# Linear attention beside a feed-forward block: y's heads rotated over partition blocks and banks, a second bank for the keys' transposes, and new orders

**Profile.** One profiled execution on the slowest core, in us unless ns is written; L12 is line 12 of the kernel. 1 busy time (PEld: TensorE's weight loads), 2 busy tenths in 40 slices (PEclk: granted clock), 3 DMA queues, 4 the chain that ended last, 5 costly groups with the idle time before them and its releaser, 6 DMA issues.

```text
span 130.3 us, 2969 instructions; the slowest of 8 cores (127.0 to 130.3 us)
## 1 busy us (share of the span) xinstructions
PE 120.5 (93%) x1228; PEld 79.7 (61%) x1228; DVE 91.3 (70%) x189; ACT 64.1 (49%) x107; POOL 4.7 (4%) x14
## 2 busy tenths in 40 slices
PE   6938899999999999999859999999999999999991
PEld 2414676667765688667435575866684567847491
DVE  1699859996999399845389969989971560642433
ACT  4038958747651450566199957549830530103030
POOL 1336000000000000000000000000000000000000
PEclk9999999999999999999999999999999999999999
DMA  2999899989899950009899950000000000201102
GB/s 84 191 209 343 292 332 277 268 197 400 348 201 177 382 210 5 0 14 257 255 372 321 317 239 14 0 5 3 0 5 5 0 0 5 81 36 44 68 18 81
DMA packets 6781, 19.73 MB, mean 151 GB/s; under 512 B 1008, under 2 KB 1520, under 8 KB 6768
## 3 DMA queue, kind: packets, MB, share of 16 engines
q1 hardware_dynamic: 6480, 19.53, 49.3%
q10 hardware_dynamic: 288, 0.00, 0.1%
HBM read 18.49 MB, written 1.05 MB: 150 GB/s over the span
## 4 chain that ended last, share of the span: by engine, by line
PE 53%; DMA 30%; DVE 5%; ACT 4%; SPq 4%; issue 2%; ACTq 0%
DMA ring<-in_w_qkv 14%; DMA ring<-in_w_gating 10%; PE s_ps L704 8%; DMA ring<-in_w_proj 6%; PE gate_ps L617 6%; PE up_ps L690 5%; PE gate_ps L690 5%; PE up_ps L617 5%; PE s_ps L630 5%; PE y_ps L665 4%; PE s_ps L590 4%; PE y_ps L677 3%; DVE wl L468 3%; PE s_ps L605 2%; SPq L307 2%
## 5 line engine op out<-in xcount | busy, mean ns | idle before, releaser
L617 PE MATMUL gate_ps<-x,wg 128*128 128x512 fp8e4 x64 | 16.5, 381 | 0.0
L617 PE MATMUL up_ps<-x,wg 128*128 128x512 fp8e4 x64 | 16.4, 379 | 0.0
L496 DVE TENSOR_TENSOR st<-s_ps,mask 128x512 int32<-128x512 int32 x16 | 10.9, 685 | 6.0 <-PE y_ps L677 4.7
L394 ACT ACTIVATE act<-up 128x512 f16<-128x512 bf16 x16 | 9.9, 624 | 8.0 <-DVE up L538 8.0
L472 DVE TENSOR_SCALAR wg<-ring 128x1024 f16<-128x1024 f32 x16 | 10.9, 686 | 3.4 <-DMA ring<-in_w_gating 3.4
L385 ACT ACTIVATE gate<-gate_ps 128x512 bf16<-128x512 f32 x16 | 9.5, 593 | 4.0 <-PE gate_ps L617 3.9
L617 PEld LDWEIGHTS up_ps<-x,wg 128*128 128x128 f16 x64 | 6.2, 98 | 7.7 <-ACT up L385 0.6
L388 ACT ACTIVATE gate<-gate 128x512 bf16<-128x512 bf16 x16 | 10.1, 631 | 0.3
L385 ACT ACTIVATE up<-up_ps 128x512 bf16<-128x512 f32 x16 | 9.3, 584 | 0.0
L617 PEld LDWEIGHTS gate_ps<-x,wg 128*128 128x128 f16 x64 | 5.4, 98 | 6.1 <-issue 1.5
L571 PE MATMUL gate_ps<-zero 128*128 128x512 bf16 x24 | 7.8, 476 | 1.2 <-DVE zero L413 1.2
(11 more groups left out here) (123 smaller groups left out, 220.4 us busy)
## 6 DMA issues: line engine op xcount, KB each, us to landing
ring<-in_w_gating SPq DMA_DIRECT2D x16, 512.0 KB, 9.7
ring<-in_w_linear SPq DMA_DIRECT2D x8, 512.0 KB, 9.5
ring<-in_w_qkv SPq DMA_DIRECT2D x6, 512.0 KB, 9.2
xin<-in_x SPq DMA_DIRECT2D x4, 256.0 KB, 4.6
ring<-in_w_proj SPq DMA_DIRECT2D x2, 512.0 KB, 7.5
out<-res SPq DMA_DIRECT2D x3, 256.0 KB, 2.0
qdec<-in_qdec SPq DMA_DIRECT2D x1, 256.0 KB, 7.8
kdec<-in_kdec SPq DMA_DIRECT2D x1, 256.0 KB, 9.1
```

Of the source, the lines that this page charges most:

```text
L394: nc.scalar.activation(act8[:, n, :], up[:, n % GU_RING, :], ACT.Copy, scale=F8).then_inc(act_f16, 1)
L496: nc.vector.tensor_tensor(st[:, :, g, :].bitcast(I32), s_ps[:, :, g * CH:(g + 1) * CH].bitcast(I32), mask[:, :].rearrange("p (b i) -> p b ...
L617: ins = nc.tensor.matmul(ps[:, :], wg8[:, n, i, kb, :], x8[:, :, kb, :], start=kb == 0, stop=kb == KB - 1)
```

**Old kernel.**

- time, median of 3 runs: 132.85 us (132.82 to 147.44)
- the profiled execution, time: 132.13 us
- the profiled execution, span of the slowest core: 130.3 us
- spans of the 8 cores: 127.0 to 130.3 us
- TensorE busy: 120.5 us (93%)
- VectorE busy: 91.3 us (70%)
- ScalarE busy: 64.1 us (49%)
- 16 DMA engines, HBM read: 18.49 MB

**Task.**

```python
def _L0_attn_ref(x, w_qkv, w_proj, theta):      # 16 heads of e = 32, chunks of 128 tokens
    q, k, v = jnp.split(x @ w_qkv.T, 3, axis=-1)            # each (8, 16 heads, 512, 32)
    q, k = _lrpe(q, theta), _lrpe(k, theta)                 # [x cos(th), x sin(th)]: 64 wide
    def step(state, inp):                                   # over the 4 chunks
        qi, ki, vi = inp
        scores = jnp.einsum('bhid,bhjd->bhij', qi, ki) * diag_decay
        o = jnp.einsum('bhij,bhjv->bhiv', scores, vi) + jnp.einsum('bhid,bhdv->bhiv', qi * q_decay, state)
        state = block_decay * state + jnp.einsum('bhjd,bhjv->bhdv', ki * k_decay, vi)
        return (state, o)
    ...
    return y @ w_proj.T

def _L0_ffn_ref(x, w_gating, w_linear):                     # hidden 2048, operands in float8 e4m3
    activations = jax.nn.gelu(_qdot(x, w_gating[0])) * _qdot(x, w_gating[1])
    return _qdot(activations, w_linear)

xn = _layernorm(x, axis=-1)
x = x + _L0_attn_ref(xn, ...) * _silu(_L0_ffn_ref(xn, ...))
```

**Modification.**

`y_ps` is no longer where y is made. Head (g, h) of `new` and `old` now goes to partition block (h + g) % 4 of bank g of `s_ps`, into the first 128 columns, and `w_proj` is rolled on the host to match. `old` runs its parts outside and its groups inside. The keys' transposes alternate between `kv_ps` and `y_ps`. A score now waits for the low part of y of the chunk before, in place of the mask step, and projections 1 to 3 wait for the last of y. The orders of all engines but GpSimd are new. The diff, its orders cut to those of the DMA queue and TensorE:

```diff
@@ ORDER @@
     "sp": (
-        "xload.0 identload.0 xload.1 xload.2 xload.3 load.204 load.205 load.202 load.0 load.1 load.2 load.3 "
-        "decload.0 maskload.0 load.4 load.5 load.200 load.201 load.6 load.100 load.7 load.101 load.300 "
-        "load.203 load.102 load.8 load.9 load.10 load.11 load.301 load.12 load.103 load.13 load.104 load.14 "
-        "load.15 load.105 load.106 load.107 store.0 store.1 store.2 store.3 "
+        "xload.0 identload.0 load.204 xload.1 load.205 xload.2 xload.3 load.100 load.0 load.202 load.1 "
+        "decload.0 maskload.0 load.101 load.102 load.200 load.103 load.2 load.104 load.3 load.4 load.5 "
+        "load.203 load.105 load.201 load.6 load.300 load.7 load.301 load.8 load.9 load.106 load.10 load.11 "
+        "load.12 load.13 load.14 load.107 load.15 store.0 store.1 store.2 store.3 "
     ),
     "pe": (
-        "warm.0 xt.0 warm.1 xt.1 warm.2 xt.2 warm.3 v.0 xt.3 v.1 ffn.0 v.2 ffn.1 k.0 ffn.2 k.1 q.0 ffn.3 q.1 "
-        "ffn.4 q.2 k.2 q.3 v.3 ffn.5 k.3 ffn.6 kt.0 score.0 kt.1 ffn.7 kv.0 ffn.8 kt.2 ffn.9 new.0 ffn.10 "
-        "score.1 kt.3 ffn.11 kv.1 ffn.12 old.1 score.2 new.1 ffn.13 kt.4 ffn.14 kt.5 ffn.15 score.3 kv.2 "
-        "old.2 lin.0 new.2 lin.1 old.3 proj.0 new.3 proj.1 lin.2 proj.2 lin.3 proj.3 "
+        "warm.0 xt.0 warm.1 xt.1 v.0 xt.2 v.1 xt.3 v.2 ffn.0 k.0 ffn.1 k.1 q.0 ffn.2 q.1 ffn.3 v.3 k.2 ffn.4 "
+        "k.3 ffn.5 q.2 ffn.6 q.3 ffn.7 score.0 kt.0 ffn.8 kt.1 ffn.9 kv.0 new.0 kt.2 ffn.10 score.1 ffn.11 "
+        "kt.3 ffn.12 kv.1 old.1 kt.4 new.1 ffn.13 score.2 ffn.14 kt.5 ffn.15 old.2 kv.2 new.2 proj.0 score.3 "
+        "lin.0 old.3 lin.1 new.3 lin.2 proj.1 lin.3 proj.2 proj.3 "
     ),
...
-WARM = (17, 4, 1, 2, 0)
+WARM = (17, 6, 0, 0, 0)
...
+        kt_ps = [kv_ps, y_ps]
...
         def proj_bank(n, cols):
 
+            if n == 0:
+                return y_ps[:, :]
             if cols.start == 0:
-                return s_ps[:, n, 0:cols.stop]
+                return s_ps[:, n - 1, 0:cols.stop]
             return kv_ps[:, 0:cols.stop - cols.start]
+
+        def y_out(h, g):
+
+            return slice((h + g) % HG * E, ((h + g) % HG + 1) * E), g, slice(0, CH)
...
-                    nc.scalar.activation(k_tok[:, n % 2, :, :].rearrange("p g d -> p (g d)"), kv_ps[:, :], ACT.Copy
+                    nc.scalar.activation(k_tok[:, n % 2, :, :].rearrange("p g d -> p (g d)"), kt_ps[n % 2][:, :], ACT.Copy
...
-                    nc.scalar.activation(y_hi[:, n, :, :].rearrange("p g i -> p (g i)"), y_ps[:, :], ACT.Copy, scale=1 / Q_SCALE
+                    nc.scalar.activation(y_hi[:, n, :, :], s_ps[:, :, 0:CH], ACT.Copy, scale=1 / Q_SCALE
...
                     nc.vector.scalar_tensor_tensor(
-                        y_lo[place].rearrange("p g i -> p (g i)"), y_ps[:, :], 1 / Q_SCALE,
-                        y_hi[place].bitcast(F32).rearrange("p g i -> p (g i)"), ALU.mult, ALU.subtract).then_inc(y_lo_ready, 1)
+                        y_lo[place], s_ps[:, :, 0:CH], 1 / Q_SCALE, y_hi[place].bitcast(F32), ALU.mult, ALU.subtract).then_inc(y_lo_ready, 1)
...  score:
-                        pe.wait_ge(st_ready, G * n)
+                        pe.wait_ge(y_lo_ready, n)
...  kt:
-                    elif part == 0:
-
+                    elif n >= 2:
+
+                        pe.wait_ge(ktok_ready, n - 1)
                         pe.wait_ge(upd_ready, c)
-                    else:
-                        pe.wait_ge(ktok_ready, n)
                     for g in range(G):
-                        ins = nc.tensor.transpose(kv_ps[:, g * P:(g + 1) * P], k_rot[:, g, part, c * CH:(c + 1) * CH], ident[:, :])
+                        ins = nc.tensor.transpose(kt_ps[part][:, g * P:(g + 1) * P], k_rot[:, g, part, c * CH:(c + 1) * CH], ident[:, :])
...
                 if kind == "old":
 
                     pe.wait_ge(state_step, STATE_DONE[n - 1])
-                    pe.wait_ge(y_lo_ready, n)
-                    for g in range(G):
-                        for part in range(2):
+                    pe.wait_ge(st_ready, G * (n + 1))
+                    for part in range(2):
+                        for g in range(G):
                             for h in range(HG):
-                                ins = nc.tensor.matmul(y_ps[heads[h], g * CH:(g + 1) * CH], state[heads[h], g, part, :],
-                                                       q_rot[heads[h], g, part, toks], start=g == 0 and part == 0, stop=False,
-                                                       tile_position=(h * E, h * E), skip_group_check=True)
+                                ins = nc.tensor.matmul(s_ps[y_out(h, g)], state[heads[h], g, part, :], q_rot[heads[h], g, part, toks],
+                                                       start=part == 0, stop=False, tile_position=(h * E, (h + g) % HG * E),
+                                                       skip_group_check=True)
                     ins.then_inc(old_done, 1)
                 if kind == "new":
-                    if n == 0:
-
-                        for bank in range(BANKS):
-                            pe.wait_ge(job_free[bank], jobs_in(bank))
+                    pe.wait_ge(st_ready, G * (n + 1))
                     for g in range(G):
-                        pe.wait_ge(st_ready, G * n + g + 1)
                         for h in range(HG):
-                            ins = nc.tensor.matmul(y_ps[heads[h], g * CH:(g + 1) * CH],
-                                                   v_tok[:, n, g * P + h * E:g * P + (h + 1) * E], st[:, h, g, :],
-                                                   start=n == 0 and g == 0, stop=True, skip_group_check=True)
+                            ins = nc.tensor.matmul(s_ps[y_out(h, g)], v_tok[:, n, g * P + h * E:g * P + (h + 1) * E], st[:, h, g, :],
+                                                   start=n == 0, stop=True, skip_group_check=True)
...  proj:
-                        pe.wait_ge(st_ready, G * C)
-                    pe.wait_ge(y_lo_ready, n + 1)
+                        pe.wait_ge(ktok_ready, 2 * (C - 1))
+                    pe.wait_ge(y_lo_ready, 1 if n == 0 else C)
...
-    w_proj = as_np(L0_attn_w_proj).reshape(DIM, KB, P).transpose(2, 1, 0).reshape(P, KB * DIM)
+    w_proj = as_np(L0_attn_w_proj).reshape(DIM, G, HG, E)
+    w_proj = np.stack([np.roll(w_proj[:, g], g, axis=1) for g in range(G)], axis=1)
+    w_proj = w_proj.reshape(DIM, KB, P).transpose(2, 1, 0).reshape(P, KB * DIM)
```

**Estimate beforehand.** TensorE was taken to bound the kernel. The terms 3.1 + 2.1 + 1.0 - 1.2 - 1.0 summed to 4.0 us saved from 132.85 us, giving 128.9 us, range 126.8 to 132.4.

**Outcome.** Change in run time: -3.0%.

| | before | after |
|---|---|---|
| time, median (range), us | 133.58 (132.82 to 147.44), 5 runs | 129.32 (128.85 to 143.59), 5 runs |
| ratio after / before, 95% interval | | 0.9698 [0.9644, 0.9752] |
| the profiled execution, time / slowest span, us | 132.13 / 130.3 | 129.64 / 127.9 |
| spans of the 8 cores, us | 127.0 to 130.3 | 123.2 to 127.9 |
| TensorE busy on the slowest core, us | 120.5 | 118.9 |

The kernel is 3.0% faster. 3.0% of the 132.85 us that the prediction started from is 4.0 us.

A forecast was written before the change was run, and what follows sets the result against it.

The forecast's parts named there:

- What bounds the kernel: From 13.6 to 127.7 us TensorE is busy almost throughout; time falls by its work that disappears and waits that close.
- The old-state products: TensorE's 192 old-state matmuls, spread over sixteen tiles and four banks, fall from 32 to 13 to 18 ns apiece, saving 3.1 us.
- The wait before the first update: Before TensorE's first update, the second key bank and the later position of kv.0 close a 2.1 us wait.
- The earlier start: At the first projection, loads for the values' weights conversion move ahead of x, winning 1 us.
- k.2's weights: At k.2, which already waited for its weights at 45.14 us, the wait grows, taking back 1.2 us.
- Scores waiting for y: In the attention stretch each score waits for the low part of y of the chunk before, taking back 1 us.
- the rival by which the time was to end at 136 us: Sixteen tiles run no faster than four and score waits cost about 4 us against 2.1 won; slower was given 0.07.

**Why the prediction was right, and where its terms were not.**

The forecast was 4.0 us less and 128.9 us; measured were 3.0%, or 4.0 us, and 129.32 us. The direction and the size came out right, but only the two largest terms of the sum had their size. The others missed by as much as the sum itself, and the misses partly cancelled: that the total came out so close is in part luck.

**What bounds the kernel: right.** It was said that TensorE is the bound and that time falls only by work that disappears or waits that close. After the change TensorE is busy in 35.02 of 35.02 us of the attention stage and stands still for 0.04 us in all between 19.97 and 125.25 us.

**The old-state products, 3.1 us: right, and the main cause.** It was argued that four diagonal tiles limit these small products, since the update products get through much faster, and that sixteen tiles would bring them from 32 to between 13 and 18 ns apiece. They took 17 ns (3.2 us for 192, where it was 6.1), and the three bursts shrank from 5.85 to 3.03 us, 2.8 us of the 3.1. With the tile placement alone put back the bursts were 1.95 us each, where the changed kernel has 1.07, and only 0.6% of the 3.0% was left (ratio 0.9935). This is the main cause of the measured outcome. The trace shows one product to be no faster (278 ns against 269), so the gain is overlap. The Trainium skill says in "TensorEngine Tiling (Array Packing)", section Key Properties, that different tiles can execute LdWeights and Matmul in parallel. The trace agrees, at 1.9 times the rate for four times the tiles. What the prediction didn't mention is that the loop order belongs to it: with the sixteen tiles kept and the two parts of a group put next to each other again, the bursts took 1.37 us in place of 1.07. A product whose tile is still busy seems to hold back the ones behind it. The Trainium skill says in "TensorE: Matmul & The Clock Gate", section Step-by-step: what each phase is for, that matmuls stay in program order; this loop-order run agrees with it (0.9 us for three bursts), though it shows the cost and not the mechanism.

**The wait before the first update, 2.1 us: right in size on the slowest core, wrong in cause.** It was put down to a second bank for the keys' transposes and the later place of the update. With the second bank taken out of the changed kernel no wait came back (107.12 us from the first v projection to the last projection's second part, against 107.21). What had made the wait was ScalarE, which stood 3.29 us for the projection weights' transfer with the key copy behind it in its queue. With that conversion alone moved behind the copy in the kernel before, the wait before the update vanished on every core, and up to 1.5 us of it came back at the next feed-forward tile. So the wait closes with the update at its old place too; what the later place does by itself was not tried. In the changed kernel the weights are converted at 54.0 us, where it was 65.6. The size also holds for the slowest core alone: others had waited between 0 and 1.7 us.

**The earlier start, 1 us won: the step that failed.** It was reasoned that v's weights gate the first projection and that moving them ahead of x brings it forward. It does on four cores (11.84 to 13.11 us). On the other four the second block of x, now behind a 512 KB piece, lands so late that its transposes start at 13.7 to 14.4 us (10.51 on the slowest core before), and the projection starts at 14.45 to 15.13 us. Since the time is that of the slowest core, the change loses 1.5 us there (13.62 to 15.13 between the two profiled slowest cores). With the four loads of x and the rest of the old start put back, the first v projection started at 13.20 to 14.08 us on all eight cores, but a weight piece came late instead (1.86 us of waiting on the slowest core) and the ratio was 0.9705, no better. On top of the late start TensorE idled 3.3 to 4.4 us on these four cores and its clock fell to half, which made the first v projection 4.66 us in place of 2.77. Over the whole stretch from that projection to the last that is 1.6 us more than on core 1, which kept the clock (108.79 against 107.21 us). The term was +1.0 and is about -3.1 on the slowest core. The Trainium skill says in "TensorE: Matmul & The Clock Gate", section Part 1: The HAM clock gate, that the throttled state is the default and that activity releases it. The trace agrees: 0.50 in the stretch behind the idle time, 1.00 on the cores that idled 1.2 to 1.7 us. In the profile with the tile placement put back, whose start is the same, one core lost the clock after a gap of 1.41 us and one kept it after 2.57 us, so the length of this gap is not all that counts. The remedy was tested: with 14 more dummy matmuls in that gap no core had a mean clock below 0.995 in four executions, no span was over 125.5 us although x came as late as 14.10 us, and the time was 127.01 us (ratio 0.9608).

**k.2's weights, 1.2 us lost: nothing of it.** It was assumed that the pieces still come at the old rate, so that the third k projection, if it came up earlier, would wait longer; what it had waited on the slowest core before was 0.17 us. It doesn't wait at all: on core 1 it starts at 42.41 us, right behind the matmul ahead of it, and ScalarE had its weights converted at 38.65 us.

**Scores waiting for y, 1 us lost: nothing of it.** The new waits are there, but each is met before TensorE arrives. On core 0, timeline of the second score and the low part of y that it waits for:

```profile
85.53 0.69 DVE L538 SCALAR_TENSOR_TENSOR y_lo<-s_ps,y_hi 128x512 fp32r<-128x512 f32 x1
...
86.57 1.17 PE L636 MATMUL s_ps<-q_rot,k_rot 32*128 32x128 f32 x32
```

The low part is ready at 86.22 us and the score starts at 86.57; that 0.35 us is the smallest margin of the three (0.8, 0.35 and 0.7 us). The new order puts a feed-forward tile or a projection between each `new` and the next score for this. That is the rival by which the time was to end at 136 us; neither of its halves came true.

Taken together, two terms that took back 2.2 us were not there, and a term of +1.0 was -3.1: errors of +2.2 and -4.1 us on the slowest core of the profiled pair. On that pair the first v projection starts 1.51 us later and the stretch behind it is 3.93 us shorter (112.72 and 108.79 us), so TensorE ends 2.42 us earlier (127.64 and 125.22 us); on core 1 the start is 0.83 us earlier and the stretch 2.93 us shorter. Of the 3.93 us the bursts give 2.82, the update's wait 2.11, the third k projection's wait 0.17 and a pause inside the second score of the kernel before 0.57 (it took 2.57 us where the others took 2.00); the moved transposes take 0.44 and the clock 1.6. That makes 3.6, and 0.3 us stay unexplained. The medians lie further apart than the pair, since the profiled execution of the kernel before, 132.13 us, was faster than any of the 5 behind its median.

**What to carry to other kernels.**

Where small products of 32 rows and 32 columns are on TensorE's path, spread them over all sixteen tiles and visit every tile once before any is visited again: here that halved their time, and the price was a rotated head order that a roll of the next weights on the host paid for. When a wait ends on an engine's copy, look at what stands ahead of that copy in the engine's own queue before buying another buffer. Moving one transfer forward moves another back, on the slowest cores most of all, so judge a start on all eight cores; and where a gap before dense matmuls can't be closed, fill it.

**What the runs showed of the hardware.**

- Sixteen 32x32 tiles gave 17 ns per instruction against 30 to 32 with four diagonal tiles, with the same 270 to 280 ns for each one. The 32-column updates reach 12 ns (2.3 us for 192), so 17 is not the floor of issue; what limits it was not tried.
- Four row groups that write one bank at the same time, in different partition blocks, did so in both kernels without a visible penalty: with y in one bank (before) the bursts took 1.95 to 2.16 us, in four banks on the diagonal 1.95.
- On the eight cores of one execution idle gaps of 3.3 to 4.4 us before the second block's transposes went with half the clock, gaps of 1.2 to 1.7 us didn't. The clock fell while TensorE still idled, at about 12.6 to 13.1 us, and was back at about 19.5 to 19.9 us, during the first v projection. In the profile with the diagonal tiles a gap of 1.41 us went with the loss (clock 0.55 from 12.3 to 15.0 us) and one of 2.57 us didn't (1.00), so no length of a gap can be read from these rows as a limit.
- The same order of transfers landed the same 256 KB block in time for statistics at 7.77 us on core 1 and at 10.96 us on core 0. Which cores are late differs between executions; why was not tried.
